# Four-layer convolution kernel: conv2 and conv3 of neighbouring images alternate by chunks, and the spectrum, edges, splits and statistics run in other phases

### What does this kernel compute?

```python
x = x + _L0_conv_ref(_gn(x), w0, b0, offsets)   # every channel shifted by its own offset, then a 64x64 product
x = x + _L1_conv_ref(_gn(x), K)                 # one 3x3 stencil on every channel
x = x + _L2_conv_ref(_gn(x), w1, ..., w2, ...)  # as below
x = x + _L3_conv_ref(_gn(x), w3, b3)            # rfft2, a high-pass mask, 3x3 weights in frequency, irfft2

def _L2_conv_ref(x, ...):
    edge = jax.image.resize(_haar_edge(x), x.shape, method='bilinear')
    h = _bn(_conv3x3(x, w1, b1), ...)
    h = jnp.where(h > 0, h, a_prelu[0] * h)
    h = _bn(_conv3x3(h, w2, b2), ...)
    return x + h + edge

def _gn(v, G=32, eps=1e-5):
    g = v.reshape(B_, G, C_ // G, H_, W_)
    m = jnp.mean(g, axis=(2, 3, 4), keepdims=True)
    s = jnp.var(g, axis=(2, 3, 4), keepdims=True)
    return ((g - m) / jnp.sqrt(s + eps)).reshape(v.shape)
```

### Which lines change?

The matmuls and their count stay as they are. In an iteration, TensorE now goes through 17 pairs: conv2 of chunk q of image i, conv3 of chunk q-1 of image i-1, and, from q = 2, two chunks of layer 0 of image i+1. conv2 keeps three PSUM banks, conv3 and layer 0 get two each. The split of layer 3 (`split3`) of image i-1 moves from the conv3 phase to the first five chunks of layer 1 of the next iteration, three chunks at a time, and with it go its stores to `rows3` and the first loads of `planes`; on SyncE they stand behind all loads of X. The spectrum begins after chunk 7 of layer 1 instead of chunk 3 and runs on for seven steps of conv1 instead of three; the edges begin at chunk 7 of conv1. Statistics and splits of layer 0 of image i+1 move to layer 1 and to the start of conv1, and the gather of `moved` to the last spectrum steps. The split of layer 1 is done whole in the last pairs.

Shown are the constants, SyncE, TensorE and ScalarE; VectorE and GpSimd follow the same order (`center`, `variance` and `split3` of image i-1 at the start of layer 1, `stats0` of i+1 in its chunks 2 to 8).

```diff
-FFT_AT = 3
-L0_AT = 4
-X_AT = 2
-GN1_AT = 8
-L0_WITH = 4
+FFT_AT = 7
+FFT_L1 = K1 - FFT_AT
+FFT_GAP = 4
+FFT_C1 = STEPS - FFT_L1 - FFT_GAP
+PAIRS = K1 + 2
+L0_AT = 2
+L0_WITH = 2
+GN0_AT = 9
+GN1_AT = 10
...
 def split3_with(k):
 
-    return {12: (10, 11), 13: (12, 13), 14: (14,)}.get(k, (k - 2,) if k >= 2 else ())
+    return range(3 * (k - 1), 3 * k) if 1 <= k <= K1 // 3 else ()
+
+
+def split0_with(k):
+
+    return range(2 * k, 2 * k + 2) if 0 <= k < K0 // 2 else ()
+
+
+def split1_with(q):
+
+    return range(3 * (q - GN1_AT - 2), min(3 * (q - GN1_AT - 1), K0)) if q >= GN1_AT + 2 else ()
+
+
+def stats0_with(k):
+
+    return range(2 * (k - 2), 2 * (k - 1)) if 2 <= k <= K0 // 2 + 1 else ()
 
...
+        C2B, C3B, L0B = PS[0:3], PF[0:2], PF[2:4]
...
-            return {K0 - 2: (UNITS - 2,), K0 - 1: (UNITS - 1, UNITS)}.get(k, (k // 2 - 1,) if k % 2 == 1 and k >= 3 else ())
+            return (UNITS - 1, UNITS) if k == K0 - 1 else (k - FFT_C1,) if k >= FFT_C1 else ()
...
+            def store_rows(b):
+                for u in range(UNITS):
+                    store_t3(b, u)
+                t3_stored(b)
+                for g in range(RING):
+                    load_planes(b, g)
+
             def iteration(eng, i, buf, back, front):
                 n, b = i + 1, i - 1
+                if front:
+                    eng.wait_ge(lo[1], due(i, TC[1], TC[1]))
+                    for u in range(UNITS):
+                        load_x(n, u)
+                if back:
+                    store_rows(b)
+                t0_after = {GN0_AT + 2 - FFT_AT + u: u for u in range(K1 - GN0_AT - 2)}
+                t0_after |= {FFT_L1 + FFT_GAP + u: u + K1 - GN0_AT - 2 for u in range(UNITS - (K1 - GN0_AT - 2))}
+                done = 0
                 for s in range(STEPS):
                     if back:
                         spectrum_step(b, s)
-                    if front and X_AT <= s < X_AT + UNITS:
-                        if s == X_AT:
-                            eng.wait_ge(lo[1], due(i, TC[1], TC[1]))
-                        load_x(n, s - X_AT)
+                    if front and s in t0_after:
+                        store_t0(n, t0_after[s])
+                    if front and s >= max(t0_after):
+                        if s == max(t0_after):
+                            front_done(n)
+                            eng.sem_inc(gathering, 1)
+                        upto = C * (s + 1 - max(t0_after)) // (STEPS - max(t0_after))
+                        gather(eng, offset_reg, range(done, upto))
+                        done = upto
                 if front:
-                    for u in range(UNITS):
-                        store_t0(n, u)
-                    front_done(n)
-                    eng.sem_inc(gathering, 1)
-                    gather(eng, offset_reg, range(C))
                     eng.wait_ge(ed_mm, due(i, EDGES, EDGES))
                     eng.wait_ge(c1_mm, due(i, K0, K0))
                     for u in range(UNITS):
                         load_moved(eng, n, u)
-                for k in range(K1):
-                    if k == 3 and back:
-                        eng.wait_ge(f_mm[0], due(b, FFTS, FFTS))
-                    for c in split3_with(k):
-                        if c == K1 - 1 or c % 2 == 1 and c < K1 - 2:
-                            store_t3(i, min(c // 2, UNITS - 1))
-                    if back and k % 2 == 1 and k >= 5 and (k - 5) // 2 < EARLY:
-                        store_out(b, 1 - buf, (k - 5) // 2)
-                t3_stored(i)
-                for g in range(RING):
-                    load_planes(i, g)
-                if back:
-                    for u in range(EARLY, UNITS):
+                if back:
+                    for u in range(UNITS):
                         store_out(b, 1 - buf, u)
 
             def tail(eng, b, buf):
+                store_rows(b)
...
-            def layer1(i, k):
+            def layer1(i, k, back):
                 s0, n = chunk(k)
                 if k == 0:
                     eng.wait_ge(fl[1], due(i, 1, 1))
                     eng.wait_ge(pads, due(i, 3, 3))
+                    if back:
+                        eng.wait_ge(c2_ev, due(i - 1, K1, K1))
...
-            def conv2(i, k):
-                s0, n = chunk(k)
-                eng.wait_ge(c1_lo, due(i, K0, min(k + 1, K0)))
-                if k < 2:
-                    eng.wait_ge(c1_act, due(i, 2 * K0, 2 * (K0 - 1 + k)))
-                if k >= CB:
-                    eng.wait_ge(c2_ev, due(i, K1, k - CB + 1))
-                products(bank(PS[k % CB], n * W), conv_terms(P2w, lambda which, dx, part: win(Hb, s0 - 1 + which, n, part, dx - 1)))\
-                    .then_inc(c2_mm, 1)
-
-            def conv3(b, k):
-                s0, n = chunk(k)
-                u = min(k // 2, UNITS - 1)
-                if k == 0:
-                    eng.wait_ge(fl[3], due(b, 1, 1))
-                if k % 2 == 0 and k // 2 < UNITS:
-                    eng.wait_ge(y_in[u % 2], due(b, 32 * SLOT_UNITS[u % 2], 32 * (u // 2 + 1)))
-                if k >= CB:
-                    eng.wait_ge(c3_ev, due(b, K1, k - CB + 1))
-
-                def rhs(which, dx, part):
-                    off = (u % 2) * (U + 2) * YROW + (s0 - U * u + which) * YROW + part * (W + 2) + 2 - dx
-                    return at(Y, 2 * (U + 2) * YROW, [[YROW, n], [1, W]], off)
-                products(bank(PS[k % CB], n * W), conv_terms(P3w, rhs)).then_inc(c3_mm, 1)
+            def pair(i, b, q, fore, back):
+
+                a, c = (k if on and 0 <= k < K1 else None for k, on in ((q, fore), (q - 1, back)))
+                if a is not None:
+                    s0, n = chunk(a)
+                    eng.wait_ge(c1_lo, due(i, K0, min(a + 1, K0)))
+                    if a < 2:
+                        eng.wait_ge(c1_act, due(i, 2 * K0, 2 * (K0 - 1 + a)))
+                    if a >= 3:
+                        eng.wait_ge(c2_ev, due(i, K1, a - 2))
+                    products(bank(C2B[a % 3], n * W),
+                             conv_terms(P2w, lambda which, dx, part: win(Hb, s0 - 1 + which, n, part, dx - 1))).then_inc(c2_mm, 1)
+                if c is not None:
+                    s0, n = chunk(c)
+                    u = min(c // 2, UNITS - 1)
+                    if c == 0:
+                        eng.wait_ge(fl[3], due(b, 1, 1))
+                        if fore:
+                            eng.wait_ge(ed_act, due(i, 5 * EDGES, 5 * EDGES))
+                    if c % 2 == 0 and c // 2 < UNITS:
+                        eng.wait_ge(y_in[c // 2 % 2], due(b, 32 * SLOT_UNITS[c // 2 % 2], 32 * (c // 4 + 1)))
+                    if c >= 2:
+                        eng.wait_ge(c3_ev, due(b, K1, c - 1))
+
+                    def rhs(which, dx, part):
+                        off = (u % 2) * (U + 2) * YROW + (s0 - U * u + which) * YROW + part * (W + 2) + 2 - dx
+                        return at(Y, 2 * (U + 2) * YROW, [[YROW, n], [1, W]], off)
+
+                    products(bank(C3B[c % 2], n * W), conv_terms(P3w, rhs)).then_inc(c3_mm, 1)
...
                 n, b = i + 1, i - 1
                 for k in range(K1):
-
-                    layer1(i, k)
-                    if back and k == FFT_AT:
-                        eng.wait_ge(l0_ev, due(i, K0, K0))
+                    layer1(i, k, back)
+                    if back and k < 2:
+                        average(3, b, k)
+                    if front and GN0_AT <= k < GN0_AT + 2:
+                        if back and k == GN0_AT:
+                            eng.wait_ge(gv[3], due(b, 6, 6))
+                        average(0, n, k - GN0_AT)
                     if back and k >= FFT_AT:
                         spectrum_step(b, k - FFT_AT)
                 if back:
-                    spectrum_step(b, STEPS - 7)
+                    spectrum_step(b, FFT_L1)
+                if front:
+                    eng.wait_ge(gv[0], due(n, 6, 6))
+                elif back:
+                    eng.wait_ge(gv[3], due(b, 6, 6))
                 average(2, i, 0)
                 if back:
-                    spectrum_step(b, STEPS - 6)
+                    spectrum_step(b, FFT_L1 + 1)
                 average(2, i, 1)
                 if back:
-                    spectrum_step(b, STEPS - 5)
-                    spectrum_step(b, STEPS - 4)
+                    spectrum_step(b, FFT_L1 + 2)
+                    spectrum_step(b, FFT_L1 + 3)
                 for k in range(K0):
                     conv1(i, k)
-                    if back and k < 3:
-                        spectrum_step(b, STEPS - 3 + k)
-                    if back and k == 3:
+                    if back and k < FFT_C1:
+                        spectrum_step(b, FFT_L1 + FFT_GAP + k)
+                    if back and k == FFT_C1:
                         for s in range(4):
                             eng.wait_ge(f_lo[s], due(b, FFTS * (2 if s == 1 else 1), FFTS * (2 if s == 1 else 1)))
```

(213 more changed lines are left out.)

37 lines of the change are left out of this document (2 added, 35 removed).

### What did one profiled run look like?

How to read it: one execution, slowest core, us unless ns; L and a number is a source line. 1 busy time by engine, 2 the same in 40 slices (tenths; PEclk the granted TensorE clock), 3 DMA queues, 4 the chain that set the end, 5 groups by cost and what they waited for, 6 DMA issues and landing times.

```text
span 9260.4 us, 161999 instructions
## 1 busy us (share of the span) xinstructions
PE 8603.9 (93%) x54400; PEld 4749.2 (51%) x54400; DVE 5478.0 (59%) x9877; ACT 4093.7 (44%) x8130; POOL 1996.7 (22%) x2282
## 2 busy tenths in 40 slices
PE   3899999999999999999999999999999999999998
PEld 1455555555555455554555555555555555555554
DVE  3656665566655566655666555666556566556653
ACT  1444543444543445434445434455344454344552
POOL 1122211222212222212222122222122221122221
PEclk9999999999999999999999999999999999999999
DMA  3444455554555444555445555445554455544445
GB/s 83 93 104 98 102 116 115 113 102 97 113 111 120 104 98 102 115 115 112 103 98 111 113 118 105 98 101 116 114 116 102 99 109 111 120 104 100 99 85 105
DMA packets 2011334, 981.76 MB, mean 106 GB/s; under 512 B 1976278, under 2 KB 1977031, under 8 KB 2010439
## 3 DMA queue, kind: packets, MB, share of 16 engines
q1 hardware_dynamic: 1741126, 850.97, 43.2%
q10 hardware_dynamic: 269312, 119.57, 7.1%
HBM read 544.12 MB, written 532.46 MB: 116 GB/s over the span
## 4 chain that ended last, share of the span: by engine, by line
PE 63%; DVE 9%; ACT 9%; issue 7%; DMA 5%; POOL 4%; SPq 2%; ACTq 0%; POOLq 0%; DVEq 0%
PE PS L436 63%; DMA Y<-rowsy 5%; DVE Hb L974 3%; POOL X L1221 2%; ACT leak L645 2%; ACT g L645 2%; ACT stage L645 1%; POOL ebuf L1218 1%; POOL ebuf L1217 1%; ACT z L645 1%; ACT A L645 1%; DVE ST L875 1%; DVE A L919 1%; SPq L257 1%; ACT relu L704 1%
## 5 line engine op out<-in xcount | busy, mean ns | idle before, releaser
L436 PE MATMUL PS<-Y,P3w 128*128 128x448 f16 x8640 | 1686.9, 352 | 174.1 <-DMA Y<-rowsy 147.0
L436 PE MATMUL PS<-A,PKw 128*128 128x448 f16 x8640 | 1668.2, 348 | 98.7 <-issue 52.0
L436 PE MATMUL PS<-Hb,P2w 128*128 128x448 f16 x8640 | 1585.4, 344 | 33.7 <-DVE X L983 33.7
L436 PE MATMUL PS<-A,P1w 128*128 128x448 f16 x8064 | 1599.5, 353 | 17.0 <-DVE P1w L948 17.0
L645 ACT ACTIVATE last_tmp<-PS,PR 128x448 f32<-128x448 f32 (+1 forms) x480 | 295.1, 615 | 2739.9 <-PE PS L436 2739.9
L436 PEld LDWEIGHTS PS<-Y,P3w 128*128 128x128 f16 x8640 | 817.8, 99 | 986.4 <-issue 271.5
L436 PEld LDWEIGHTS PS<-A,PKw 128*128 128x128 f16 x8640 | 810.8, 97 | 874.7 <-issue 93.9
L436 PEld LDWEIGHTS PS<-Hb,P2w 128*128 128x128 f16 x8640 | 801.5, 96 | 813.2 <-issue 46.7
L436 PEld LDWEIGHTS PS<-A,P1w 128*128 128x128 f16 x8064 | 773.7, 97 | 785.3 <-issue 24.8
L1227 POOL TENSOR_TENSOR X<-X,last_tmp 128x448 f32<-128x448 f32 (+1 forms) x480 | 532.3, 1109 | 2741.5 <-ACT last_tmp L645 2741.5
L875 DVE BATCH_NORM_STATS2 ST<-X 128x6 f32<-128x448 f32 (+1 forms) x1792 | 1051.7, 611 | 22.0 <-ACT X L645 22.0
(11 more groups left out here) (91 smaller groups left out, 9368.4 us busy)
## 6 DMA issues: line engine op xcount, KB each, us to landing
shifted<-stage SPq DMA_DIRECT2D x448, 232.0 KB, 3.6
moved<-shifted SPq DMA_DIRECT2D x2048, 50.8 KB, 2.1
A<-moved SPq DMA_DIRECT2D x448, 232.0 KB, 9.2
planes<-rows SPq DMA_DIRECT2D x512, 203.0 KB, 3.7
rowsy<-ystage SPq DMA_DIRECT2D x512, 199.5 KB
X<-x SPq DMA_DIRECT2D x448, 224.0 KB, 3.9
Y<-rowsy ACTq DMA_DIRECT2D x384, 256.5 KB, 4.9
rows<-stage SPq DMA_DIRECT2D x384, 232.0 KB, 4.5
```

Source lines behind the costliest of these rows:

```text
L436: mm = nc.tensor.matmul(dst, lhs, rhs, start=opens and t == 0, stop=t == len(terms) - 1)
```

### How long did it take before?

| what | value |
|---|---|
| median of three runs | 9268.19 us |
| the profiled execution's own time | 9262.19 us |
| its span in the profile | 9260.4 us |
| TensorE matmuls busy | 8603.9 us, 93% |
| VectorE busy | 5478.0 us, 59% |
| ScalarE busy | 4093.7 us, 44% |
| GpSimd busy | 1996.7 us, 22% |
| mean granted TensorE clock | 0.976 of full speed |
| moved by the DMA engines | 981.76 MB, mean 106 GB/s |

### What was predicted before the run?

TensorE, 93% busy, was taken to bound the kernel, so only its idle time could be won; 30 x (12 + 4.8 - 4.7) = 363 us, less some 90, plus 20, gave 9268 + 293, about 9560 us, range 9190 to 9760.

### Did it help?

New time over old: 1.1635, so slower.

The changed kernel takes 10784.45 us (median of 4 runs, 10779.29 to 10796.02) against 9268.99 us before: a ratio of 1.1635, 95% interval 1.1615 to 1.1655. It is 16% slower.

A forecast was written before the change was run, and what follows sets the result against it.

The forecast's parts named there:

- the term for the loss in layer 1: Layer 1, steady images: TensorE's wait for planes and the stage ring's hold on ScalarE's evictions, 12 us an image.
- wait for Y, new less old: At conv3: the old Y wait goes, -4.7 us an image; a new one before the first conv3 adds 4.8 us.
- other short waits: Across the kernel: other short waits thin out, taking some 90 us off the sum.
- splits of the last image: Last image: its splits, which nothing hides now, add 20 us.
- a wait of 8 us an image for planes: Layer 1: planes arrive at 37 us, TensorE asks at 29 us, so it waits at least 8 us.
- the mean rate of the prediction, 216 GB/s: Layer 1 transfers: at the queue's mean 216 GB/s, 6.4 MB of X and stage stores need 29.6 us.
- The steady wait of 4.7 us an image: conv3 running alone, before the change: TensorE's wait for Y, 147.0 us in all, should go.

### Why was the prediction wrong, and what the time went into?

The prediction was slower by 3%, 9560 us; measured were 10784 us, 16%. The direction was right and the size was not. The sum had three faults: the term for the loss in layer 1 was too small, and the gathers and the slower clock behind waits were not in it at all. Read from the whole spans, its terms compare as follows.

| term, us over the whole kernel | predicted | read from the traces |
|---|---|---|
| layer 1: waits for planes and for ScalarE's evictions, steady images | 360 | 652 |
| conv1: wait for ystage, behind the gathers | none | 507 |
| the same matmuls at a lower clock | none | 323 |
| wait for Y, new less old | 3 | 42 |
| other short waits | -90 | -40 |
| splits of the last image | 20 | 21 |
| wait for A | none | 10 |
| sum | 293 | 1515 |

**What bounds it.** The prediction said that TensorE, 93% busy, bounds the kernel and that a change can only move its idle time. That holds for idle time: 1194.7 of the 1517.9 us are new idle time. But busy time moved too, by 323.2 us for the same matmuls. After each long wait the clock drops: 18 matmuls took 5.61 us after a 6.00 us wait instead of 3.62, with a granted clock of 0.64 from 4720 to 4726 us, and the mean granted clock of the kernel went from 0.976 to 0.92. It comes back with the waits: with the stage stores left out, the gathers made into four large ones behind the last spectrum step, and Y early, it was 0.98 and busy time 8587.3 us. This price, 10 us an image (323.2 / 31), was missing from the sum. Not all of it stands behind long waits: the steps between layer 1 and conv1 ran at 0.68 (4787 to 4803 us) with no wait over 1.11 us, and the corresponding steps before (4700 to 4722 us) at 0.92. The Trainium skill, in "TensorE: Matmul & The Clock Gate", section on HAM oscillation, describes the same for a kernel that waits for transfers between groups of matmuls; the trace agrees, with 0.64 behind the wait of 6.00 us.

**The main cause: the stage stores of layer 3, through a ring of two units, in layer 1.** The split of layer 3, its stores and the first loads of planes had moved into the 29 us before the spectrum starts. The prediction saw this. It worked out a wait of 8 us an image for planes from the volume of 6.4 MB and a mean rate, named the ring of two units and ScalarE's evictions behind it, and took 12 us for both without a working for the rest. That is the mis-sized term: TensorE's waits for planes (468.5 us, 32.5 of them in the last image) and for ScalarE's late evictions (215.8 us) come to 21 us a steady image, before the clock. And most of it does not come from the volume of X. With an eighth of X's bytes the kernel still took 10666 us, and with X's loads placed between the stores 10683 us. With the layer-3 stores left out and the splits kept in their place it took 9945 us, 840 us less, and both waits vanished but for 11.5 us at one place. A store is issued, lands 4.9 us later (median), and only then may the unit after next be written into its slot; the stores went out at 3.9 us a unit, where the mean rate of the prediction, 216 GB/s, would give 2.1 us for the 464 KB. ScalarE waits this out in its program's order, 705.0 us in all, with finished PSUM banks of layer 1 queued behind. Before, one chunk was split per chunk of conv3 and the same wait was 33.1 us. Letting the first planes come without the stores gained only 62 us, as ScalarE's wait stayed (867.3 us). What is shown is that the stores and the wait for them make this loss. How much of it is the landing time with only two slots, and how much the stores' own traffic of 3.2 MB an image, no run separates. The Trainium skill, in "DMA: Bandwidth & Descriptors", section on the anatomy of one DMA, puts most of the fixed cost of a transfer on GpSimd's path in the receipt of the write, not its setup; no run here splits a landing into its parts.

**What was not foreseen: gathers between the stores of ystage.** This is the largest single miss, 507 us against nothing. SyncE issues 64 gathers an image at about 1 us each; the change puts 12 or 13 of them ahead of each of the last four ystage stores. ystage has two slots, so ScalarE, VectorE and TensorE stopped in conv1 (508.4 us, 16 us an image). With four gathers a step that wait was 75.0 us and the kernel took 10425 us, 360 us less. Part came back as a wait for A (112.7 to 314.9 us): before, conv2 alone hid the gathers and layer 0 came long after; now layer 0 begins at the third pair, so the gathers have no place that is free.

**Y.** The steady wait of 4.7 us an image was to vanish and 4.8 us to appear before the first conv3. Both happened: one wait of about 6 us an image, 189.2 us in all against 147.0. That the size came so close is partly luck. The second Y load was issued 5 us after the last edge matmuls began and not 8, and it took 8.4 us to land (4914.65 to 4923.07 us) and not 5, as the loads of A had begun just before it. With four gathers a step these loads came later, the same landing took 5.0 us, and the wait fell to 84.7 us in all. With Y issued in chunk 11 of conv1 instead of behind its end, together with other shifts, 10.4 us were left.

**Short waits that thin out.** Of the 90 us taken off for them 40 came. TensorE's waits for z rose from 135.8 to 183.8 us, while those for the eviction of conv2 fell from 48.2 to 3.8 us and 69.1 us without a releaser in the profile went away.

**The alternation itself.** With the stage stores and the shift of the channels left out, Y early and the gathers behind the last step, the kernel took 9013 us with TensorE at 95%. So the alternation is not what makes the changed kernel slow; its loss lies in what had to move to make room for it. What part the traffic of the left-out stores has in that number stays open.

### What carries over to other kernels?

When a stage that goes through a small ring is squeezed into a shorter time, estimate its pace from the landing time of one slot and the number of slots as well as from bytes and a mean rate (here 3.9 us a unit against 2.1), and look at what the waiting engine has behind it in its own order. On an issuing engine, count the issue time of everything put ahead of a transfer that another engine waits for. And price a wait of TensorE with the slower matmuls after it: here 323 us of busy time came on top of 1195 us of idle time.

### What did the runs show of the hardware?

- A store's landing took longer with loads issued just before it. With all X loads ahead of the stores, planes could be loaded 4.5 us after the last stage store was issued (4738.95 to 4743.47 us). With X loads between the stores it was 7.5 us (4361.56 to 4369.04 us), and the last unit's stores took 7.2 us to land (median) instead of 4.3. So part of what the reordering gave at the start was lost at the end.
- Four large gathers, issued in 2.45 us, still held back the ystage stores behind them on the same queue (ScalarE waited 206.1 us for these; the gathers of 812 KB took 8.1 us to land). Twelve or thirteen small ones held them by their issue time (12.2 to 12.7 us; each landed in 2.1 us).
- Loads of Y issued 2 to 3 us after the loads of A had begun took 8.4 us to land (median, 4905 to 4935 us); over the whole kernel the median was 4.5 us.
